# The first stage of a fused attention and expert layer: expert-weight splitting moved to a later stage, row steps moved to another engine, and keys and values placed behind the next tile's turn

**Trace summary.** How to read it: one execution, slowest core, us unless ns; L and a number is a source line. 1 busy time by engine, 2 the same in 40 slices (tenths; PEclk the granted TensorE clock), 3 DMA queues, 4 the chain that set the end, 5 groups by cost and what they waited for, 6 DMA issues and landing times.

```text
span 1815.4 us, 46170 instructions
## 1 busy us (share of the span) xinstructions
PE 1620.7 (89%) x13286; PEld 919.3 (51%) x13287; DVE 1208.0 (67%) x2682; ACT 987.9 (54%) x1884; POOL 583.9 (32%) x972
## 2 busy tenths in 40 slices
PE   4676674988999999999999999999999899999776
PEld 2566672444555555555555555555555355554333
DVE  3888877665777777777777777777777244444555
ACT  2556661555666666666666666666666533333332
POOL 1456562566212112112112211211111333332554
PEclk8899996999999999999999999999999899999898
DMA  5476764010001001001001101100100155554777
GB/s 143 130 245 206 240 176 124 22 28 24 24 24 47 23 23 47 23 23 46 25 23 38 32 23 31 39 23 25 45 23 24 41 174 172 173 171 149 233 232 228
DMA packets 126985, 160.87 MB, mean 89 GB/s; under 512 B 28352, under 2 KB 77504, under 8 KB 126816
## 3 DMA queue, kind: packets, MB, share of 16 engines
q1 hardware_dynamic: 108336, 121.15, 21.8%
q0 software_dynamic: 12992, 35.77, 7.1%
q10 hardware_dynamic: 5616, 3.45, 0.6%
HBM read 99.03 MB, written 61.15 MB: 88 GB/s over the span
## 4 chain that ended last, share of the span: by engine, by line
PE 74%; DVE 10%; DMA 5%; issue 5%; ACT 4%; POOL 1%; ACTq 1%; DVEq 0%; SPq 0%; another core or an unknown queue 0%; POOLq 0%
PE PS L1209 28%; PE PS L1156 27%; PE PS L1259 10%; DMA arena<-expert_rows,cur 3%; PE PS L1221 3%; DVE pm L967 3%; PE PS L1242 2%; ACT arena L671 1%; ACT arena L683 1%; PE PS L1127 1%; DVE arena L1030 1%; PE PS L1104 1%; DVE arena L841 1%; PE PS L1110 1%; DMA eb_bc<-in_expert_b 1%
## 5 line engine op out<-in xcount | busy, mean ns | idle before, releaser
L967 DVE TENSOR_REDUCE pm<-PS 128x1 f32<-128x512 f32 (+3 forms) x1280 | 731.7, 603 | 300.6 <-PE PS L1156 290.2
L712 ACT ACTIVATE arena<-PS 128x512 f32<-128x512 f32 (+1 forms) x1152 | 607.8, 575 | 280.8 <-PE PS L1156 270.0
L1156 PE MATMUL PS<-arena 96*64 96x512 f16 (+7 forms) x5120 | 725.2, 355 | 38.7 <-DVE pm L967 19.2
L1209 PE MATMUL PS<-arena 128*33 128x512 f32 (+3 forms) x2560 | 660.9, 533 | 1.0 <-POOL arena L541 1.0
L1156 PEld LDWEIGHTS PS<-arena 96*64 96x64 f16 (+1 forms) x5120 | 353.4, 110 | 368.8 <-issue 145.5
L541 POOL TENSOR_SCALAR_AFFINE_SELECT arena<-arena 128x256 f32<-128x256 f32 (+1 forms) x256 | 110.9, 433 | 406.6 <-ACT arena L712 403.3
L1209 PEld LDWEIGHTS PS<-arena 128*33 128x33 f32 x2560 | 173.1, 111 | 84.8 <-POOL arena L541 3.2
L1156 PE MATMUL PS<-later,deny 128*64 128x128 f16 x1024 | 173.5, 222 | 0.0
L1259 PE MATMUL PS<-w_hi,arena 128*128 x576 | 172.5, 381 | 0.3 <-issue 0.3
L729 ACT ACTIVATE arena<-PS 128x1024 f16<-128x1024 f32 x72 | 73.8, 1024 | 150.9 <-PE PS L1242 148.9
L1007 DVE SCALAR_TENSOR_TENSOR arena<-PS,eb_bc 128x512 f32<-128x512 f32 x72 | 49.8, 692 | 127.4 <-PE PS L1259 114.4
(11 more groups left out here) (172 smaller groups left out, 1640.1 us busy)
## 6 DMA issues: line engine op xcount, KB each, us to landing
expert_rows<-arena SPq DMA_DIRECT2D x72, 256.0 KB
arena<-q_pieces SPq DMA_DIRECT2D x96, 128.0 KB
arena<-k_pieces SPq DMA_DIRECT2D x96, 128.0 KB
v_rows<-arena SPq DMA_DIRECT2D x8, 1056.0 KB, 6.8
arena<-v_rows SPq DMA_DIRECT2D x32, 264.0 KB
arena<-in_x SPq DMA_DIRECT2D x8, 1024.0 KB, 7.3
xn_rows<-arena SPq DMA_DIRECT2D x16, 512.0 KB, 4.8
arena<-in_expert_w SPq DMA_DIRECT2D x32, 256.0 KB, 4.1
```

Source lines behind the costliest of these rows:

```text
L712: a.activation(probs[kk % 4][:, a_ * CH:a_ * CH + w], PS[:, s2_bank(k, x), 0:w], ACT.Exp, scale=SCALE).then_inc(s["exp_done"], 1)
L967: v.reduce_max(pm[:, c, r, p:p + 1], PS[:, S1_BANK[n], 0:w], AX).then_inc(s["s1_done"], 1)
L1156: last = t.matmul(PS[h:h + P // 2, bank, cols], lhsT[:, h:h + P // 2], rhs, start=start, stop=stop)
L1209: last = t.matmul(PS[rows_, 6 + c % 2, CH - wds[a]:CH], v_sb[pu % 2][:, j + a, :], probs[pk % 4][:, a * off:a * off + wds[a]], start=p_ in ...
```

**Starting point.**

| | before |
|---|---|
| median of 3 runs | 1820.86 us (1820.57 to 1823.75) |
| profiled execution, its own time | 1817.12 us |
| span in the profile | 1815.4 us, mean granted clock 0.961 |
| TensorE, VectorE, ScalarE, GpSimd busy | 89%, 67%, 54%, 32% of the span |
| first stage | from about 50 us to about 285 us |
| attention stage, 500 to 1000 us | TensorE 494.20, VectorE 362.82, ScalarE 322.40, GpSimd 96.64 us busy |

**Task.**

```python
xn  = layernorm(x)                                   # x: 2 x 2048 x 512
out = x + attention(xn) + experts(xn)

# attention, 16 heads of 32 columns, latent 128
c      = einsum('bhsd,hld->bhsl', xh, Wdkv);  c = layernorm(c) * ln_g + ln_b
q_lat  = einsum('bhsd,hdl->bhsl', xh, einsum('hij,hlj->hil', Wq, Wuk))
scores = einsum('bhsl,bhtl->bhst', q_lat, c) / sqrt(128), causal mask
oh     = softmax(scores) @ einsum('bhsl,hld->bhsd', c, Wuv)
attn   = einsum('bhsd,hed->bhse', oh, Wo_h) -> (b, s, 512) @ Wo.T + bo

# experts: 8 of 512 x 512, the top 2 per row by xn @ gate_w + gate_b
experts = mean over the two of relu(xn @ expert_w[e] + expert_b[e])
```

**Modification.** Five things are edited. (1) GpSimd's split of the expert weights leaves the first stage; in the attention stage it is done once per (batch, head) pair, at units 13, 14 and 15 of 20, out of a buffer that was unused there. (2) The normalised rows and their low half are computed on GpSimd instead of VectorE. (3) The key bias is added by TensorE, with a 33-row float16 matmul behind each key matmul, and the key's high and low halves are each one instruction over 512 columns instead of four over 128. (4) On TensorE the turn of tile p+3 is placed ahead of keys and values of tile p, and on ScalarE its copy and the square root are placed ahead of the key and value copies. (5) The means and the reciprocal deviations have a buffer per batch.

```diff
 GpSimd, first stage, step:
-                at = ahead_tile(i, p, 0, more)
-                if at:
...
-                    g.tensor_tensor(hi, w, ws_col[:].to_broadcast([P, E]), ALU.mult)
-                    lnk(g.tensor_tensor(w, w, ws_col[:].to_broadcast([P, E]), ALU.mult))
-                    g.tensor_tensor(lo, w, hi, ALU.subtract).then_inc(s["stage_free"], 1)
+                at = ahead_tile(i, p, ROWS_AHEAD, more)
+                if at:
+                    n, u, tl, ii = at
+                    if tl == 0:
+                        pool.wait_ge(s["rs4_done"], count(ii * B + u + 1))
+                    pool.wait_ge(s["xr_done"], count(n - CT + 1))
+                    pool.sem_inc(s["row_from"], 1)
+                    g.tensor_scalar(xn[:, tl, :], x_in[u][:, tl, :], mv[:, u, tl, 0:1], rs4[:, u, tl:tl + 1],
+                                    ALU.subtract, ALU.mult).then_inc(s["xn_done"], 1)
+                    pool.wait_ge(s["xh_done"], count(n + 1))
+                    g.tensor_tensor(x16[:, tl, 1], xn[:, tl], x16[:, tl, 0], ALU.subtract).then_inc(s["xl_done"], 1)
                 at = ahead_tile(i, p, QUERIES_AHEAD, more)
 GpSimd, attention stage:
+    SPLIT = (13, 14, 15)
+            def split(it, kk):
...
+                if k == SPLIT[0]:
+                    pool.wait_ge(s["stage_in"], count((n + 1) * 16))
+                    g.tensor_tensor(hi, stage, ws_col[:].to_broadcast([P, E]), ALU.mult)
+                if k == SPLIT[1]:
+                    g.tensor_tensor(stage, stage, ws_col[:].to_broadcast([P, E]), ALU.mult).then_inc(s["scaled"], 1)
+                if k == SPLIT[2]:
+                    pool.wait_ge(s["scaled"], count(n + 1))
+                    g.tensor_tensor(lo, stage, hi, ALU.subtract).then_inc(s["stage_free"], 1)
 SyncE, head_moves, ahead of the last max_row of a head:
+                sp.wait_ge(s["stage_free"], count(sh))
+                sp.dma_start(stage, ew_v[:, ds(sh, 1), :].rearrange("p n o -> p (n o)")).then_inc(s["stage_in"], 16)
 ScalarE, step: keys and values now stand behind the turned copy and the square root
-                    for k in range(KB):
-                        last = a.activation(k_hi[:, k, tl * P:(tl + 1) * P], PS[:, 5, k * P:(k + 1) * P], ACT.Identity,
-                                            bias=bk[:, k:k + 1])
+                    a.activation(k_hi[:, :, tl * P:(tl + 1) * P], PS[:, 5, :].rearrange("p (k c) -> p k c", k=KB),
+                                 ACT.Copy).then_inc(s["kh_done"], 1)
 VectorE, step: the normalised rows and their low half are gone, and
-                    for k in range(KB):
-                        c = slice(tl * P, (tl + 1) * P)
-                        last = v.scalar_tensor_tensor(out=k_lo[:, k, c], in0=PS[:, 5, k * P:(k + 1) * P], scalar=bk[:, k:k + 1],
-                                                      in1=k_hi[:, k, c], op0=ALU.add, op1=ALU.subtract)
+                    v.tensor_tensor(k_lo[:, :, c], PS[:, 5, :].rearrange("p (k c) -> p k c", k=KB), k_hi[:, :, c],
+                                    ALU.subtract).then_inc(s["kl_done"], 1)
 TensorE, step: keys and values now stand behind the turn of tile p+3, and
-                        last = t.matmul(PS[:, 5, k * P:(k + 1) * P], bdk[:, k, :], xrT[tl % 2][:, k, :], start=True, stop=True)
+                        t.matmul(PS[:, 5, k * P:(k + 1) * P], bdk[:, k, :], xrT[tl % 2][:, k, :], start=True, stop=False)
+                        last = t.matmul(PS[:, 5, k * P:(k + 1) * P], bk_hl[0:HD + 1, k * P:(k + 1) * P], ones2[0:HD + 1, :],
+                                        start=False, stop=True)
 Set-up: the bias row and a row of ones
-                t.matmul(PS[:, 4, HK * k:HK * (k + 1)], wuk[:, c], b_t[:, HK * k:HK * (k + 1)], start=True, stop=True)
+            t.matmul(PS[:, 4, :], ones, bwuk, start=True, stop=True)
+            link(v.tensor_copy(bk_hl[0:HD + 1, :], PS[0:HD + 1, 4, :]))
+            link(v.tensor_tensor(bk_hl[HD:HD + 1, :], PS[HD:HD + 1, 4, :], bk_hl[HD:HD + 1, :], ALU.subtract))
+            link(v.memset(ones2[:], 0.0))
```

More of the change, by code:

```diff
@@ L72, in layer_kernel @@
         ident16 = sb("ident16", [P, P], f16)
-        bk = sb("bk", [P, KB], f32)
+        ones2 = sb("ones2", [HD + 1, P], f16)
         gw_hl = sb("gw_hl", [P, KB, 2, NE], f16)
@@ L115, in layer_kernel @@
         bwuv = t0(H * HD)
+        bwuk = t0(H * HD)
         ones = t0(P)
@@ L126, in layer_kernel @@
         q_hi, q_lo, k_hi, k_lo = (tA(KB * CH, f16).rearrange("p (k s) -> p k s", k=KB) for _ in range(4))
+        bk_hl = tA(E, f16)
         v_st = [tA(CT * H * V1).rearrange("p (h t f) -> p h t f", t=CT, h=H) for _ in range(2)]
-        stage = [tA(E) for _ in range(2)]
         tA = carve(arena1)
@@ L136, in layer_kernel @@
         prod = tA(E)
-        tA(E + 2 * P + 64)
+        tA(2 * E + 2 * P + 64)
         bdq_hl, bdg_hl = (tA(2 * KB * P, f16).rearrange("p (z k c) -> p z k c", z=2, k=KB) for _ in range(2))
@@ L141, in layer_kernel @@
         stats = sb("stats", [P, CT, 6], f32)
-        mv = sb("mv", [P, CT, 2], f32)
+        mv = sb("mv", [P, 2, CT, 2], f32)
         sd4 = sb("sd4", [P, CT], f32)
-        rs4 = sb("rs4", [P, CT], f32)
+        rs4 = sb("rs4", [P, 2, CT], f32)
         lg = sb("lg", [P, CT, NE], f32)
@@ L193, in layer_kernel @@
             "wot_ps wot_done comb_ps comb_hi comb_done gates_done dve0 "
-            "bd_done x_in0 x_in1 stage_in0 stage_in1 stage_free pool_link mv_done sd4_done xn_done xh_done xl_done tp_ps "
-            "xt_done y_ps q_ps g_ps prod_done var_done sd_done rs_done xr_done tr2_ps xrt_done qh_done ql_done "
+            "bd_done x_in0 x_in1 stage_in scaled stage_free pool_link mv_done sd4_done rs4_done xn_done xh_done xl_done tp_ps "
+            "row_from aggr_at xt_done y_ps q_ps g_ps prod_done var_done sd_done rs_done xr_done tr2_ps xrt_done qh_done ql_done "
             "k_ps kh_done kl_done vv_ps v_done lg_done dve_rows dve_gates x_out0 x_out1 q_out0 q_out1 k_out0 k_out1 v_out0 v_out1 "
@@ L243, in layer_kernel @@
         xn_v = xn_dram.rearrange("(b g p) d -> b p g d", b=B, p=P)
-        ew_v = expert_w.rearrange("e (k p) o -> p e k o", p=P)
+        ew_v = expert_w.rearrange("e (k p) o -> p (e k) o", p=P)
+        w_hi_v = w_hi[:, :, :].rearrange("p e (k o) -> p (e k) o", k=KB)
+        w_lo_v = w_lo[:, :, :].rearrange("p e (k o) -> p (e k) o", k=KB)
+        stage = x_g0[:, :].bitcast(f32)
+        assert NE * KB == BH
         out_v = out.rearrange("b (t p) d -> b t p d", p=P)
@@ L361, in step @@
             def step(i, p, more):
-                at = ahead_tile(i, p, 1, more)
-                if at:
[L365 to L368, removed]
                 at = ahead_tile(i, p, ROWS_AHEAD - 1, more)
@@ L426, in head_moves @@
                         max_row(sh + 1, 1 - u, c)
-            sp.wait_ge(s["stage_free"], count(NT))
             load_head(0, 0)
@@ L496, in _ @@
                             pattern=[[-1, P]], channel_multiplier=1).then_inc(s["consts"], 1)
-            base = _n[0]
             def step(i, p, more):
-                at = ahead_tile(i, p, 0, more)
+                at = ahead_tile(i, p, ROWS_AHEAD, more)
                 if at:
                     n, u, tl, ii = at
[L504 to L508, removed]
-                    g.tensor_tensor(hi, w, ws_col[:].to_broadcast([P, E]), ALU.mult)
-                    lnk(g.tensor_tensor(w, w, ws_col[:].to_broadcast([P, E]), ALU.mult))
-                    g.tensor_tensor(lo, w, hi, ALU.subtract).then_inc(s["stage_free"], 1)
-                    assert cnt[0] == 1
+                    if tl == 0:
[6 more added lines that the diff above has]
+                    g.tensor_tensor(x16[:, tl, 1], xn[:, tl], x16[:, tl, 0], ALU.subtract).then_inc(s["xl_done"], 1)
                 at = ahead_tile(i, p, QUERIES_AHEAD, more)
@@ L557, in norm @@
                                 whole[:, :, 0:HD], rden[:].to_broadcast([P, CT, HD]), ALU.mult).then_inc(s["norm_done"], 1)
+            def split(it, kk):
+                u, k = divmod(kk, NU)
+                n = it * 2 + u
+                hi, lo = (w[:, ds(n, 1), :].rearrange("p n o -> p (n o)") for w in (w_hi_v, w_lo_v))
+                if k == SPLIT[0]:
[6 more added lines that the diff above has]
+                    g.tensor_tensor(lo, stage, hi, ALU.subtract).then_inc(s["stage_free"], 1)
             def heads(it, more, span, ids_from):
                 for n, kk in enumerate(span):
+                    if kk < 2 * NU and kk % NU in SPLIT:
+                        split(it, kk)
                     if (kk < 2 * NU or more) and kk % NU in DIAG:
@@ L581, in _ @@
             pool.wait_ge(s["ids_in"], 16)
+            pool.wait_ge(s["stage_free"], count(BH))
             def gathers(i, first):
@@ L638, in _, with spread @@
                 a.activation(comb_hl[:, 0, k, :], PS[:, 4 + k, :], ACT.Copy, scale=WS).then_inc(s["comb_hi"], 1)
-            def spread(chunk):
+            def spread(chunk, u):
```

(63 more changed lines are left out.)

**Estimate beforehand.** The prediction took VectorE to pace the first stage before the change, and a three-engine loop to limit the gain after it. Sum: 1821 - 18 (steady tiles) - 6 (stage's end) + 2.5 (set-up) = 1799 us, range 1775 to 1812.

**Outcome.** Run time stayed within half a per cent, up by 0.22%.

| | before | after |
|---|---|---|
| median | 1819.0 us (42 runs, 1812.32 to 1824.19) | 1823.32 us (42 runs, 1820.04 to 1825.63) |
| ratio after to before | | 1.0022, 95% interval 1.0017 to 1.0028 |
| profiled execution: time, span | 1817.12 us, 1815.4 us | 1821.61 us, 1819.9 us |

The kernel became slower by 0.22%. The forecast was 1799 us, with 1775 to 1812 as its range; the time moved the other way and lies outside the range.

What follows compares the result with a forecast made beforehand.

Steps and rivals of the forecast that it cites:

- VectorE would lose about 2.1 us of work a tile: First stage: rows and their low half go to GpSimd, four key subtractions become one; VectorE has 2.1 us less a tile.
- a loop through GpSimd, ScalarE and VectorE: First stage: a chain of waits across three engines, handoffs of 0.4 included, expected to take about 6.0 us a tile.
- VectorE sets the pace of the kernel before: First stage, 32 tiles: VectorE taken as the limit, busy 37.98 of 45 us against 30.63 for TensorE.
- The next normalised row there about 0.8: First stage, step of the three-engine loop: GpSimd makes the next tile's normalised row in about 0.8 us.
- the 18 us of expected gain: First stage: four tiles take 26.7 us where they took 28.9, so 2.2 x 8 = 18 us gained.
- The router block and the statistics: First stage: VectorE's router block and the statistics at a chunk's start add some 2.7 us per four tiles.
- The way to slower: First stage: GpSimd steps of 1.2 us, late handoffs, loop 7 us, chunk 31 us, time 1832 us; slower had chance 0.06.
- the longer set-up: Before the first stage's tiles: set-up was expected to grow by about 2.5 us.
- 6 us gained at the stage's end: First stage's end: the last weight load (5.08 us) and three steps behind it held the last scaling; 6 us gained.
- TensorE gains four short matmuls (about 0.3): First stage: four short matmuls were expected to add about 0.3 us to TensorE's work per tile.
- The attention stage would stay the same: Attention stage: three expert-weight steps of about 1.1 us arrive on GpSimd, fall between masks, and leave its time unchanged.

**Why the prediction was wrong.**

The prediction was 1799 us, within 1775 to 1812; the kernel took 1823.32 us. The main cause of the measured outcome: the normalised row went from VectorE, where it took 0.88 us, to GpSimd, where the same instruction takes 2.07 us, and there it stands in the loop of waits that sets the pace of the first stage. With the row alone put back on VectorE and all else of the change kept, the kernel took 1792.32 us; with it on GpSimd 1823.32 us; the kernel before took 1819.0 us.

In what follows a chunk is four tiles of 128 rows, and the turned copy is ScalarE's copy of a tile after TensorE has turned it. The pace is the time from one turned copy to the one four tiles later.

- **VectorE would lose about 2.1 us of work a tile: right, and it did not help.** Its busy time fell from 37.98 to 24.19 us in the same 45 us. The prediction also saw that this relief would be cut short by a loop through GpSimd, ScalarE and VectorE, and named its steps: key copy, key low half, reciprocal, scaling, next row, the copies, square root. The trace shows this loop with these steps.
- **VectorE sets the pace of the kernel before: not shown.** It was read from the busy time alone. The waits of that kernel, 136 to 268 us, show that there too engines waited for one another, TensorE for the turned copy and ScalarE for the row (columns: engine, line <- releaser: us in total, times, longest us):

```profile
PE PS L1104 <- ACT arena L683: 36.1, 19, 5.0
ACT arena L657 <- DVE arena L841: 32.9, 18, 5.2
```

- **"The next normalised row there about 0.8": the term that failed.** No row stood behind it: the trace of the kernel before has no such instruction on GpSimd, and the four steps of 128x512 that GpSimd did in the first stage took about 1.0 to 1.2 us each. It measured 2.07 us. The loop was put at 6.0 us and took 6.95 us; the other terms together were 5.2 us in the forecast and 4.9 us in the trace. Four tiles came to 29.0 us, the old pace to within 0.2 us, and the 18 us of expected gain were gone. (The router block and the statistics, put at 2.7 us a chunk, cost about 1.4: three turns took 6.96, 6.95 and 6.80 us and the fourth 8.27.) With a row of 1.04 us in the same place four tiles took 25.6 us and the kernel 1804.65 us; with the row at 2.07 us but the reciprocal moved ahead of the key low half, which takes two steps out of the loop, 25.6 us and 1803.37 us. Both show that the length of this loop set the pace; the second, in which GpSimd's work is unchanged, shows that its load did not.
- **The way to slower was named, but slower had a chance of 6% only.** It had the loop at 7 us, by 1.2 us for each GpSimd step and late handoffs, and the time at 1832 us. The length of the loop came true (6.95 us), the reason did not: GpSimd's scaling, the other of its steps in the loop, took 1.05 us, and the row alone made the difference. With 1.4 us in place of 2.7 a chunk took 29 us and not 31, so the time was 1823 and not 1832 us. A single unmeasured instruction in a loop deserved more than 6%.
- **The first tiles were left out of the sum.** Before the loop fills, rows are made one after another: on GpSimd the first four start at 48.16, 52.12, 56.07 and 62.28, on VectorE before at 47.01, 48.86, 51.30 and 57.13. The fourth turned copy came 5.8 us late. Of this about 0.9 us is the longer set-up (VectorE's step on the output bias starts at 44.37 instead of 43.44), where 2.5 us had been forecast. The cheaper row on GpSimd gave 3.2 us of it back, the row on VectorE 5.6 us.
- **6 us gained at the stage's end: 3.3 us came.** The last four turned copies took 3.7 us less than before. The wait for the last weight load is gone, but keys and values now trail by one more place, and at the end they run one behind the other: from the last turned copy to the routing work it took 17.83 us before and 18.22 us after. Without the bias matmuls it took 12.76 us, so they used up what the missing load had given.
- **"TensorE gains four short matmuls (about 0.3)": too small by about four times.** The key block took 1.0 us in the kernel without the bias matmuls, and 2.3 us with them (270.40 to 272.66): each pair of a key matmul and its 33-row bias takes 0.58 us. In the steady part it was hidden: without them four tiles took 28.85 us. At the end it was not: 4.64 against 3.23 us a tile, and 1817.25 us for the kernel without them.
- **The attention stage would stay the same: right.** The last two landmarks, the routing work and the end of the span, are 4.3 and 4.5 us late.

Put together, the forecast was 2.5 us lost in the set-up, 18 us gained in the steady part and 6 us at the end. The two traces show 5.8 us lost up to the fourth turned copy, 1.8 us lost in the steady part, 3.3 us gained at the end and 0.2 us lost behind it, which makes the 4.5 us between the spans. The steady part, where the row's term stands, is by far the largest miss.

Removing the reordering of keys and values, or the weight split, was not tried by itself, so how the 27.6 us that the kernel with the row back on VectorE gains divide among the other parts is open.

The Trainium skill, GPSIMD Engine Reference, section "Engine selection", says to keep elementwise work on VectorE, that GpSimd is about twice as slow for instructions with two inputs, and that with one input it is roughly at line rate. For two inputs the trace is milder: the low half of the rows, the same subtraction, took 1.16 us on GpSimd against 0.78 us on VectorE, one and a half times. For one input with two per-row scalars it disagrees: 2.07 us against 0.88 us on average in the kernel before, and against a median of 0.54 us with the row put back on VectorE. The measurement decides.

**What to carry to other kernels.**

Before work is moved off the busiest engine, write out the loop that it joins: follow the engines' program order and the waits round until the same step of the next tile is reached, and add it up; busy shares cannot show it (no engine of the kernel after but TensorE was busy over 57% of the stretch, and TensorE did not set the pace). In such a loop a duration that no row shows is the largest risk, and the range has to hold what it may be. Where a loop leads, look first for a short step that stands behind work it does not need: moving one reciprocal of 0.25 us one place up took the ratio from 1.0022 to 0.9908, about 20 us.

**What the runs showed of the hardware that was not expected.**

- GpSimd took 2.07 us for 128x512 float32 with two per-row scalars (subtract, multiply; 2071 to 2082 ns in 32 of 32), but 1.04 us for 128x512 with two tensor operands, one of them a broadcast column. VectorE took 0.45 to 1.31 us for the first, with a median of 0.93 us in the kernel before and 0.54 us with the row put back; what spreads it was not tested.
- A 33-row float16 matmul of 128 columns behind each float32 matmul of 128x128 made the group of four take 2.3 instead of 1.0 us; the profile gives the small matmul 0.23 us of its own.
- The granted clock showed in the pace only where TensorE had little idle time. With the cheaper row (TensorE busy for 23.2 to 24.2 us of a chunk) four tiles took 25.28 to 25.29 us at 0.99 to 1.00 and 25.60 to 25.76 us at 0.94. With the reciprocal moved, four tiles took 28.06 us at 0.86, TensorE busy for 26.31. In the kernel after, chunks granted 0.91 and 0.98 took 29.02 and 28.96 us, TensorE busy for 24.84 and 24.21.
